# Selective scan on TensorE, VectorE, ScalarE and GpSimd: one item in eight weighed in ScalarE's copies between two turns on TensorE

**Profiler page.** One profiled execution on the slowest core, in us unless ns is written; L12 is line 12 of the kernel. 1 busy time (PEld: TensorE's weight loads), 2 busy tenths in 40 slices (PEclk: granted clock), 3 DMA queues, 4 the chain that ended last, 5 costly groups with the idle time before them and its releaser, 6 DMA issues. The chain is left out here.

```text
span 27775.6 us, 602000 instructions
## 1 busy us (share of the span) xinstructions
PE 26549.1 (96%) x242880; PEld 20092.9 (72%) x242880; DVE 25760.6 (93%) x24446; ACT 19518.1 (70%) x38384; POOL 23393.2 (84%) x10688
## 2 busy tenths in 40 slices
PE   9999999998999999999899999999989999999998
PEld 6776775775777677577577767768857776775785
DVE  8998998997899899899789989989978998998997
ACT  6776775775677677577567767757756776775775
POOL 7996995994799699599479969959948996995994
PEclk9999999999999999999999999999999999999999
DMA  3332332331333233233133323323313332332331
GB/s 109 105 102 84 108 105 85 108 111 54 100 105 104 84 107 106 84 108 111 53 100 106 105 84 105 108 83 108 111 53 102 106 103 84 105 108 85 108 110 54
DMA packets 3556218, 2683.33 MB, mean 97 GB/s; under 512 B 3255588, under 2 KB 3258876, under 8 KB 3294920
## 3 DMA queue, kind: packets, MB, share of 16 engines
q1 hardware_dynamic: 481544, 2622.33, 26.2%
q10 hardware_dynamic: 3071872, 22.20, 6.3%
HBM read 2545.73 MB, written 111.15 MB: 96 GB/s over the span
## 5 line engine op out<-in xcount | busy, mean ns | idle before, releaser
L1069 POOL TENSOR_TENSOR regB<-regB,regA 128x1024 f32<-128x1024 f32 x9216 | 21493.1, 2375 | 524.6 <-ACT carry L929 496.3
L1032 DVE TENSOR_TENSOR_SCAN regB<-regB,carry,ps 128x512 f32<-128x512 f32 x16128 | 19033.4, 1256 | 74.6 <-PE ps L817 67.5
L940 ACT ACTIVATE regB<-regB,a_neg 128x512 f32<-128x512 f32 x18432 | 12176.6, 708 | 1.2 <-issue 0.3
L817 PE MATMUL ps<-regA,regB 64*128 64x128 f32 x147456 | 10744.6, 285 | 105.4 <-DVE regB L1032 59.2
L817 PEld LDWEIGHTS ps<-regA,regB 64*128 64x128 f32 x147456 | 9008.5, 188 | 2399.5 <-issue 2138.5
L831 PE MATMUL ps<-ident,regB 128*128 128x128 f32 x73728 | 10068.8, 280 | 352.2 <-POOL regB L1069 217.9
L831 PEld LDWEIGHTS ps<-ident,regB 128*128 128x128 f32 x73728 | 7938.8, 141 | 2216.0 <-issue 775.2
L929 ACT ACTIVATE carry<-regB 128x2 f32<-128x2 f32 x9216 | 1885.8, 205 | 5514.7 <-DVE regB L1032 4967.3
L1032 DVE TENSOR_TENSOR_SCAN regB<-regB,ps 128x512 f32<-128x512 f32 x2304 | 2602.4, 1198 | 383.4 <-PE ps L817 320.6
L1059 POOL TENSOR_TENSOR regB<-regB,u 128x512 f32<-128x512 f32 x1140 | 1614.8, 1416 | 0.0
L405 POOL TENSOR_TENSOR regB<-regB,u 128x512 f32<-128x512 f32 x12 | 15.2, 1266 | 1591.7 <-DVE regB L453 1591.7
(11 more groups left out here) (117 smaller groups left out, 14527.0 us busy)
## 6 DMA issues: line engine op xcount, KB each, us to landing
regA<-c SPq DMA_DIRECT2D x1536, 1024.0 KB, 4.6
regA<-eye SPq DMA_DIRECT2D x384, 2048.0 KB, 7.7
x_keep<-regA SPq DMA_DIRECT2D x16, 1536.0 KB, 12.5
regA<-x_keep SPq DMA_DIRECT2D x16, 1536.0 KB, 10.9
regB<-xd SPq DMA_DIRECT2D x128, 192.0 KB
pad<-x_in SPq DMA_DIRECT2D x10, 1536.0 KB, 15.9
regA<-x_in SPq DMA_DIRECT2D x8, 1536.0 KB, 10.9
xd<-regB SPq DMA_DIRECT2D x64, 192.0 KB
```

Of the source, the lines that this page charges most:

```text
L817: mm = nc.tensor.matmul(b.rearrange("p (t s) -> p s t", s=2), dtuT[at, up, q, :], diag[at, cp, q, g], start=True, stop=True)
L940: nc.scalar.activation(decays[:, g % 2, s], dt[:, up, :], ACT.Exp, scale=a_neg[:, c[0], d, 2 * g + s:2 * g + s + 1]).then_inc(a_made, 1)
L1032: nc.vector.tensor_tensor_scan(ring[:, g % RING, s, way], decays[:, g % 2, s, way], b[:, s, way], 0.0 if begun else carry[:, d, at:at + 1] ...
L1069: nc.gpsimd.tensor_tensor(ring[:, g % RING], ring[:, g % RING], c_all[:, g], ALU.mult).then_inc(g_made, 1)
```

**Starting point.**

| | before |
|---|---|
| median of 3 runs | 27776.43 us |
| profiled execution, time and span | 27777.37 us, 27775.6 us |
| mean granted clock of TensorE | 0.983 |
| TensorE matmuls busy (PE) | 26549.1 us, 96% |
| TensorE weight loads busy (PEld) | 20092.9 us, 72% |
| VectorE busy (DVE) | 25760.6 us, 93% |
| GpSimd busy (POOL) | 23393.2 us, 84% |
| ScalarE busy (ACT) | 19518.1 us, 70% |

**Task.**

```python
dt = softplus(dts + dt_bias)                  # per channel and position
def step(h, inp):                             # over the 4096 positions
    dt, ut, bt, ct = inp
    h = exp(dt[..., None] * A) * h + (dt * ut)[..., None] * bt
    y = einsum('bkdn,bkn->bkd', h, ct)        # sum over the 16 states, weighed by C
    return (h, y)
y = ys + Ds * u
```

**Change tried.** The item `TURNED` (5) of each unit is no longer weighed by GpSimd. TensorE transposes its two halves, one after the other, unweighed, into a PSUM bank that the transposes of dt*u use too (`turn_h`). There the positions lie on the partitions, so C is one number a partition, and ScalarE copies each half out in four blocks of 128 columns with C as the scale (`weigh_turned`). `turn_y` then transposes three tiles back instead of one: the two weighed halves and the sum of the seven other items. The queue of SyncE fetches C for that item once a chunk, turned (`load_cT`). GpSimd makes the last addition of dt in VectorE's place (`make_dt`); VectorE's step before it (`bound_log`) now writes SBUF. The steps of the next unit's softplus move: z in item 0, Relu, Abs, Exp and Ln and the bound in item 1, dt*u in item 2. The core of the diff:

```diff
 ROWS, RT = 2, 64
 QS = T // (ROWS * RT)
 EYE = QS * NS * RT
-PE_LAG, PE_Z, PE_SKIP, PE_Y, PE_TR = 3, 1, 4, 5, 6
-ACT_B, ACT_COL, ACT_IN, ACT_LOG, ACT_YT, ACT_Y, ACT_TR = 4, 1, 2, 3, 3, 6, 7
-DVE_DT = 3
-POOL_DTU = 3
+PE_LAG, PE_Z, PE_SKIP, PE_Y, PE_TR = 3, 0, 4, 5, 6
+ACT_B, ACT_COL, ACT_IN, ACT_LOG, ACT_YT, ACT_Y, ACT_TR = 4, 3, 1, 1, 3, 6, 6
+DVE_DT = 1
+POOL_DT, POOL_DTU = 1, 2
+TURNED = 5
+ACT_H0, ACT_H1 = 7, 0
 PW = W + 2
...
                     def project_dt(c, d):
                         k, n, _, S = c
-                        wait(pe, dt_made, unit(c, d))
+                        wait(pe, sp_half, unit(c, d))
                         if d == 0:
                             if k > 1:
                                 pe.wait_ge(dw_loaded, (k - 1) * 16)
...
@@ -795,6 +813,8 @@
                     def turn_dtu(c, d):
                         pe.wait_ge(dtu_made, unit(c, d) + 1)
+                        wait(pe, h_kept, 2 * (unit(c, d) - 1))
                         for q in range(QS):
                             mm = nc.tensor.transpose(ps[:, T_BANK, q * P:(q + 1) * P],
                                                      dtu[:, q * P:(q + 1) * P],
...
-                        pe.wait_ge(g_made, J + 1)
+                        if g == TURNED:
+                            turn_h(c, d, 1, yT_mm)
+                            return
+                        pe.wait_ge(g_made, weighed(c, d, g))
                         for s in range(2):
                             for q in range(QS):
                                 at = slice(q * P, (q + 1) * P)
@@ -833,6 +856,19 @@
                                                       stop=g == PAIRS - 1 and s == 1 and q == QS - 1,
                                                       is_transpose=True)
                         mm.then_inc(yT_mm, 1)
+                    def turn_h(c, d, s, turned):
+                        pe.wait_ge(scanned, 2 * half(c, d, TURNED) + 2)
+                        wait(pe, dtT_made, min(unit(c, d) + 2, (LAST[3] + 1) * NDB))
+                        wait(pe, h_kept, 2 * unit(c, d) + s)
+                        for q in range(QS):
+                            at = slice(q * P, (q + 1) * P)
+                            mm = nc.tensor.matmul(ps[:, T_BANK, at], ring[:, TURNED % RING, s, at], ident[:],
+                                                  start=q == 0, stop=q == QS - 1, is_transpose=True)
+                        mm.then_inc(turned, 1)
                     def start_y(c, d, up):
...
-                        for q in range(QS):
-                            at = slice(q * P, (q + 1) * P)
-                            mm = nc.tensor.matmul(ps[:, Y_BANK + up, at], yT[:, at], ident[:],
-                                                  start=False, stop=q == QS - 1, is_transpose=True)
+                        pe.wait_ge(h_kept, 2 * unit(c, d) + 2)
+                        for turned in (*hT, yT):
+                            for q in range(QS):
+                                at = slice(q * P, (q + 1) * P)
+                                mm = nc.tensor.matmul(ps[:, Y_BANK + up, at], turned[:, at], ident[:],
+                                                      start=False, stop=turned is yT and q == QS - 1,
+                                                      is_transpose=True)
                         mm.then_inc(y_mm, 1)
...
                                 inputs(this, d, g, (par + d) % 2, par)
                                 if nxt and g == PE_Z:
                                     project_dt(*nxt)
+                                if nxt and g == PE_TR:
+                                    pe.wait_ge(dtT_made, unit(this, d) + 1)
+                                    turn_dtu(*nxt)
+                                if g == TURNED + 2:
+                                    turn_h(this, d, 0, h_mm)
                                 if (old := behind(this, before, d, g, PE_LAG)):
                                     sums(*old, par_of(old[0], par, this, old[1]))
                                 if g == PE_SKIP and (old := behind(this, before, d, 0, PAIRS)):
                                     start_y(old[0], old[1], par_of(old[0], par, this, old[1]))
                                 if g == PE_Y and (old := behind(this, before, d, 0, PAIRS)):
                                     turn_y(old[0], old[1], par_of(old[0], par, this, old[1]))
-                                if nxt and g == PE_TR:
-                                    pe.wait_ge(dtT_made, unit(this, d) + 1)
-                                    turn_dtu(*nxt)
...
+                    def weigh_turned(c, d, s, cp):
+                        U = unit(c, d)
+                        if s == 0:
+                            act.wait_ge(h_mm, U + 1)
+                        else:
+                            act.wait_ge(yT_mm, half(c, d, TURNED) + 1)
+                        if d == 0:
+                            act.wait_ge(cT_loaded, (c[3] + 1) * 16)
+                        if U == 0:
+                            act.wait_ge(odd_stored, odd_all(l))
+                        wait(act, y_mm, U)
+                        for q in range(QS):
+                            at = slice(q * P, (q + 1) * P)
+                            kept = nc.scalar.activation(hT[s][:, at], ps[:, T_BANK, at], ACT.Copy,
+                                                        scale=cT[:, cp, s, q:q + 1])
+                        kept.then_inc(h_kept, 1)
                     def gather_y(c, d):
...
+                                if g == ACT_COL and (old := behind(this, before, d, 0, PAIRS)):
+                                    gather_y(old[0], old[1])
                                 if g == ACT_YT and (old := behind(this, before, d, 0, PAIRS)):
                                     keep_yT(old[0], old[1], par_of(old[0], par, this, old[1]))
+                                if nxt and g == ACT_TR:
+                                    keep_turned(*nxt, np_)
                                 if g == ACT_Y and (old := behind(this, before, d, 0, PAIRS)):
                                     keep_y(old[0], old[1], par_of(old[0], par, this, old[1]))
-                                if nxt and g == ACT_TR:
-                                    keep_turned(*nxt, np_)
+                                if g == ACT_H0:
+                                    weigh_turned(this, d, 0, par)
+                                if g == ACT_H1 and (old := behind(this, before, d, 0, PAIRS)):
+                                    weigh_turned(old[0], old[1], 1, (par + (old[0] is not this)) % 2)
...
                 def _(dve):
-                    def make_dt(c, d, up):
+                    def bound_log(c, d):
                         U = unit(c, d)
                         dve.wait_ge(sp_ln, U + 1)
-                        nc.vector.scalar_tensor_tensor(ps[:, Z_BANK, :], sp_t[:, 2], LN_SLACK, ps[:, Z_BANK, :],
+                        nc.vector.scalar_tensor_tensor(sp_t[:, 1], sp_t[:, 1], LN_SLACK, ps[:, Z_BANK, :],
                                                        ALU.add, ALU.min).then_inc(sp_half, 1)
-                        dve.wait_ge(sp_half, U + 1)
-                        wait(dve, a_made, 2 * PAIRS * (U - 1))
-                        nc.vector.tensor_tensor(dt[:, up, :], ps[:, Z_BANK, :], sp_t[:, 0],
-                                                ALU.add).then_inc(dt_made, 1)
...
+                        if g == (TURNED + RING) % PAIRS:
+                            wait(dve, carried, J - RING + 1)
                         if J == 1:
                             wait_even(dve)
                         begun = isinstance(n, int) and n == 0
@@ -1041,11 +1105,19 @@
                             for g in range(PAIRS):
                                 scans(this, d, g)
                                 if nxt and g == DVE_DT:
-                                    make_dt(*nxt, par_of(nxt[0], par, this, nxt[1]))
+                                    bound_log(*nxt)
                     chunks(dve, step)
...
+                    def make_dt(c, d, up):
+                        U = unit(c, d)
+                        pool.wait_ge(sp_half, U + 1)
+                        wait(pool, a_made, 2 * PAIRS * (U - 1))
+                        nc.gpsimd.tensor_tensor(dt[:, up, :], sp_t[:, 1], sp_t[:, 0], ALU.add).then_inc(dt_made, 1)
                     def make_dtu(c, d, up):
                         k, n, _, S = c
...
+                        if g == TURNED:
+                            return
                         if d == 0:
                             pool.wait_ge(c_loaded[g // 2], (S + 1) * 16)
...
@@ -1074,6 +1148,8 @@
                             nxt = following(this, after, d)
                             for g in range(PAIRS):
                                 weigh(this, d, g)
+                                if nxt and g == POOL_DT:
+                                    make_dt(*nxt, par_of(nxt[0], par, this, nxt[1]))
```

(36 more changed lines are left out.)

**Outcome.** Run time went up by 13.3%.

The changed kernel takes 31463.43 us (median of 4 runs) against 27776.39 us before: ratio 1.1329, 95% interval 1.1315 to 1.1342. That is 3.69 ms more, 3.2 us for each of the 1152 units. The traces agree: from one copy of the turned dt*u to the next, the mean over the 1140 such intervals inside scans is 20.21 us before and 23.41 us after.

A forecast was written before the change was run, and what follows sets the result against it. The prediction took TensorE's work as the bound of the 20.0 us unit: eight more transposes add 0.8 to 0.95 us, 1152 x 0.89 = 1.03 ms over 27.78 ms, giving 28,800 us, range 28,350 to 29,200.

The forecast's parts named there:

- Three engines are full, the unit is 20.0 us: In a scan, TensorE, VectorE and GpSimd are busy 99.2%, 99.8% and 99.1%; 1152 units make about 23.1 of 27.78 ms.
- Eight more transposes make the unit 0.8 to 0.95 us longer, 28.8 ms: Turning the weighed halves back costs TensorE 0.93 us a unit, with at most 0.16 us to spare: 1.03 ms in all.
- ScalarE has the room, it is busy 74 us of 100: ScalarE's eight small copies a unit, an estimated 2 us, fit in its idle time and don't set the time.
- TensorE and ScalarE wait for each other three times in a unit over the shared bank, which can only add: Handovers of the one bank that the new turns share; said to add time, with no size given.
- GpSimd's 1.2 us and VectorE's 0.69 us bring nothing, as TensorE can't follow: Work saved per unit: GpSimd a weighing less an addition, VectorE that addition; claimed not to set the time.
- The strongest way to the other side: TensorE's 0.1 us gaps are waits that take the transposes; unit up to 0.69 us shorter, about 27.1 ms; chance faster 0.14.

The follow-up runs named there:

- the kernel with both re-placings: The whole change with softplus, its projection and dt steps back at their old items, and the second half weighed at the end of item 1: 29797.53 us.
- the kernel with the transposes alone: The changed kernel without C weighing of item 5, shared-bank turns or ScalarE's copies; moved softplus and dt kept, 8 transposes a unit added back: 28659.8 us.

**Why the prediction was right or wrong.**

The prediction was 28,800 us (28,350 to 29,200), slower, because TensorE would have to do eight more transposes a unit with nothing to spare. The kernel is slower, but 31,463 us. The main cause of the measured outcome: in each unit the in-order lists of GpSimd, TensorE and ScalarE now wait for each other in a ring, over the turned item and the bunched softplus steps, and that ring takes 23.4 us where TensorE's work takes 20.9. With ScalarE's copies and the waits around them left out, and all of TensorE's transposes kept, the kernel took 28,660 us; so 2.80 of the 3.69 ms are theirs.

Point by point:

- "Three engines are full, the unit is 20.0 us" held for the kernel before (the mean over all its units is 20.2 us). All three are below 90% after, at an unchanged granted clock of 1.00 (2.4 GHz) in the scans.
- "Eight more transposes make the unit 0.8 to 0.95 us longer, 28.8 ms" held as a price of TensorE's work: with exactly this work added, and the turned item otherwise left out, the unit was 20.89 us and the time 28,660 us, 0.88 ms over before. But the moved softplus and dt steps, which the prediction put at nothing, are not free: with them and without the turned item the kernel already took 28,207 us, 0.42 ms over before, and the transposes added 0.45 ms to it, as part of them went into waits that TensorE had there. The reading that TensorE was full rested on the starts of its matmuls, which followed each other without a gap. The page Perfetto Trace Analysis of the Trainium skill, section Identifying the Most-Contended Engine, would judge TensorE's headroom by its MFU (the share of peak arithmetic) and by how busy the weight loads are, since matmul busy time misleads. By the weight loads, the stretch before, in which they were busy 80 us of 100, had room for eight transposes; the run with them had the weight loads at 80.6 and 80.9 us of 100, no room left, and was 3.2% slower than before. In this kernel the measurement sides with the starts.
- "ScalarE has the room, it is busy 74 us of 100" is the step that failed, and with it the sum, which took the work of the busiest engine for the length of a unit. It took idle time for room. ScalarE goes through one list, and what stands at the head of it and waits holds up everything behind. The copies of the last positions, 0.2 us each, release GpSimd's weighings, and before the change ScalarE stood ready for them, waiting 5.0 ms for VectorE. The change put ahead of them two handovers with TensorE that wait (3.2 us for the turn of dt*u, now at item 6 in place of 7, and 1.15 us for the turn of the second half), eight small copies of 2.3 us in all, and four softplus steps in one item. Then GpSimd waited 5.4 ms for the copies, TensorE for GpSimd, ScalarE for TensorE. What lies in the ring of this list is the stretch behind the second turn, 4.9 us: the four copies of the second half, the decays of item 1 and the four softplus steps, ahead of item 0's last positions. The busy share of ScalarE was 69% (70% before). The page TensorE: Matmul & The Clock Gate of the Trainium skill states, in the section Architectural detail: the array is 16x 32x32, not 1x 128x128, that ScalarE's queue is strictly first in, first out. The trace agrees: no copy of last positions passes the step that waits 3.21 us.
- "TensorE and ScalarE wait for each other three times in a unit over the shared bank, which can only add" named the right place and gave it no price. One of these waits alone was worth 1.3 ms: with ScalarE's copies of the second half moved one item later, nothing else changed, the kernel took 30,153 us. The wait of 1.15 us for that turn was gone in every unit, and 1.15 x 1152 = 1.3 ms. It is by this much that the ring was longer than the next path through ScalarE's list, some 22.2 us, which then set the time.
- "GpSimd's 1.2 us and VectorE's 0.69 us bring nothing, as TensorE can't follow" was right about the outcome and wrong about why. GpSimd's work did fall, from 21.5 to 19.0 ms of weighing, and its idle time in front of the weighings grew from 0.5 to 5.4 ms. It waits for ScalarE, and TensorE waits for it: 2.9 ms before the sums, where it was 0.2 ms.
- The strongest way to the other side, that the new transposes fit in TensorE's gaps and VectorE's shorter list gives 27.1 ms, is refuted by the same run of 28,660 us, in which VectorE was short of that addition as well.

What the runs first suggested and then took back: both putting softplus back at its old items (29,921 us) and moving the second half's copies (30,153 us) looked like separate cures. Together they gave 29,798 us, so some 1.1 ms of each gain is shared: the one wait for TensorE's second turn that both removed, or a next ring that stops both; which of the two stays open. And ScalarE's copies are not in the ring as a whole: with one copy of 512 columns a half, 0.69 us in place of 1.14, they gave back 0.45 us a unit in the mean, the saving of the second set, while the saving in the first set turned into a longer wait for TensorE. The rest over 28,660 us, 1.1 ms in the kernel with both re-placings, is read from its trace as other rings, through GpSimd's dt*u, its turn, and ScalarE's list: 21.2 us a unit in two of the four directions and 22.1 us in the other two, where ScalarE has one more copy of 1.10 us. That was not tested by a run.

**What to carry to other kernels.**

When work is moved to an engine with idle time, ask which of its short instructions release others, and where in its list they come to stand; an in-order engine at 70% busy can be the one that everybody waits for. Follow a unit of a software pipeline around until it closes: if the relay over engines takes longer than the busiest engine's work, the relay sets the time, and no engine looks full. A handover at an in-order engine should be asked for as late as its user allows: one list position was worth 1.3 ms here.

**What the runs showed of the hardware.**

- Back to back 128x128 transposes in float32 cost 0.117 us each: twelve of them took 1.41 us from start to start (1555.99 to 1557.40 in the kernel with the transposes alone), at the full granted clock, though each has a duration of 0.27 us in that trace.
- ScalarE's copy from PSUM with a scale per partition takes 0.69 us for 128x512 in one piece and 1.14 us in four pieces of 128 columns.
- An addition of two 512-column tiles in SBUF took GpSimd 1.28 us; the same addition with one operand in PSUM took VectorE 0.69 us.
